# Twelve transposed units a tile instead of fourteen in a fused DLRM tower on one Trainium2 core

### Which function is being tuned?

```python
e = jnp.stack([tbl_0[ids[:, 0]], ..., tbl_31[ids[:, 31]]], axis=1)   # 1024 x 32 x 64, f32
II, JJ = np.triu_indices(32, k=1)
z = jnp.sum(e, axis=-1)
outer = jnp.einsum('bpd,pde,bpe->bp', e[:, II, :], kernels, e[:, JJ, :])
h = jnp.concatenate([z, outer, dense_ctx], axis=1)                   # 1024 x 544
h = jnp.maximum(h @ W_top1 + b_top1, 0.0)                            # 544 x 512
h = jnp.maximum(h @ W_top2 + b_top2, 0.0)                            # 512 x 256
y = h @ W_top3
```

### Which lines change?

Two squares, (2, 8) and (5, 12), become upright units. A tile then has 19 S units and 12 T units instead of 17 and 14: 304 pairs to be summed along the free axis instead of 272, and 6 groups for TensorE instead of 7. The features that are transposed for layer 1 are 320 columns instead of 288, still three blocks. The tables of orders and shares are new for every tile:

| per tile, by tables | before | after |
|---|---|---|
| sessions of group sums | 4 | tile 0: 2, tile 1: 3, others: 2 |
| ScalarE's pairs, tiles 0 / 1 / 2 / 3 / 4 to 6 / 7 | 160 / 174 / 174 / 174 / 159 / 157 | 192 / 163 / 179 / 168 / 166 / 149 |
| units (pairs) with GpSimd's add, tiles 2 / 3 / 4 to 6 / 7 | 0 / 0 / 6 (71) / 7 (80) | 2 (11) / 5 (46) / 5 (47) / 8 (93) |

```diff
-R_SLOTS = 6
-T_SLOTS = 8
+R_SLOTS = 7
+T_SLOTS = 7
...
-SUMMED_SQUARES = [(11, 12), (10, 12), (7, 8), (6, 8), (5, 8), (4, 8), (3, 4), (2, 4), (1, 4), (0, 4)]
+SUMMED_SQUARES = [(11, 12), (10, 12), (7, 8), (6, 8), (5, 8), (4, 8), (3, 4), (2, 4), (1, 4), (0, 4), (2, 8), (5, 12)]
...
-FIRST = {'kinds': None, 'within': 16, 'act': [3, 9, 16, 7, 6, 13, 16, 12, 0, 12, 16, 12, 14, 16, 1, 0, 7], 'pool': (), 'folds': ((16, 2), (20, 1), (26, 1), (30, 3)), 'z': 2, 'at': {}, 'ahead': {'x': 4.5, 'h': 0, 'l1': 3.0, 'l2': 6.25, 'l3': 2.0, 'fold': 4.0, 'x0': 2.25, 'x1': 4.75}}
-EARLY = {'kinds': 'STSTSSTTSTTSSSTSTTSSSTTTTSTSSSS', 'within': 10, 'act': [12, 12, 13, 16, 7, 3, 14, 11, 8, 10, 12, 10, 14, 9, 0, 14, 9], 'pool': (), 'folds': ((6, 1), (11, 1), (20, 1), (30, 4)), 'z': 2, 'at': {'h': 7, 'l1a': 13, 'l1b': 16, 'l2': 24}, 'ahead': {'x': 3.5, 'h': 3.75, 'l1': 0.25, 'l2': 1.5, 'l3': 4.25, 'fold': 0.5, 'x0': 3.25, 'x1': 1.25}}
-LATER = {'kinds': 'STTSTTTSSSSSTTSSSSSTTTSSTTSTSTS', 'within': 1, 'act': [16, 16, 16, 16, 0, 1, 4, 7, 6, 11, 14, 11, 16, 7, 0, 3, 15], 'pool': (4, 5, 8, 9, 13, 14), 'folds': ((7, 1), (10, 1), (24, 1), (30, 4)), 'z': 3, 'at': {'h': 10, 'l1a': 13, 'l1b': 17, 'l2': 21}, 'ahead': {'x': 2.0, 'h': 6.5, 'l1': 2.25, 'l2': 1.75, 'l3': 2.0, 'fold': 5.5, 'x0': 6.5, 'x1': 1.75}}
...
-SCHEDULES = [FIRST] + [EARLY] * 3 + [LATER] * 3 + [FINAL]
-X_AT = {1: (0, 1, 6, 13), 2: (-11, -6, 6, 13), 3: (-6, 0)}
-POOL_LAG = 3
-POOL_GATHERS = 8
+FIRST = {'kinds': None, 'within': 18, 'act': [16, 11, 9, 6, 10, 11, 14, 16, 6, 4, 5, 10, 14, 16, 16, 7, 3, 16, 2], 'pool': (), 'folds': ((19, 3), (29, 3)), 'z': 1, 'at': {}, 'ahead': {'x': 5.5, 'h': 4.75, 'l1': 4.5, 'l2': 3.5, 'l3': 5.5, 'fold': 2.0, 'x1': 7, 'x0': 1.75}}
+SECOND = {'kinds': 'STSSTSSTTSSSTSSTTSSSSSSTSTTTTSS', 'within': 14, 'act': [0, 16, 15, 10, 16, 3, 14, 14, 5, 3, 10, 14, 12, 0, 11, 0, 10, 7, 3], 'pool': (), 'folds': ((21, 1), (25, 3), (30, 2)), 'z': 2, 'at': {'h': 7, 'l1a': 11, 'l1b': 17, 'l2': 26}, 'ahead': {'x': 6.0, 'h': 4.5, 'l1': 5.25, 'l2': 4.75, 'l3': 4.5, 'fold': 2.25, 'x1': 0.75, 'x0': 6.5}}
...
+LATER = {'kinds': 'TSTSSSTSTSSTTSSSTSTSTTSSSSTSTSS', 'within': 2, 'act': [10, 12, 5, 16, 13, 15, 11, 0, 7, 7, 12, 2, 12, 7, 1, 2, 8, 10, 16], 'pool': (0, 2, 13, 14, 17), 'folds': ((16, 3), (30, 3)), 'z': 1, 'at': {'h': 7, 'l1a': 12, 'l1b': 20, 'l2': 24}, 'ahead': {'x': 6.0, 'h': 4.5, 'l1': 4.5, 'l2': 4.5, 'l3': 6.75, 'fold': 1.0, 'x1': 1.5, 'x0': 3.5}}
...
+SCHEDULES = [FIRST, SECOND, THIRD, FOURTH] + [LATER] * 3 + [FINAL]
+X_AT = {1: (-5, 0, 6, 12), 2: (-9, -5, 0, 3), 3: (-6, 0)}
+POOL_LAG = 5
+POOL_GATHERS = 6
```

More of the change, by code:

```diff
@@ L89 @@
-LATER = {'kinds': 'STTSTTTSSSSSTTSSSSSTTTSSTTSTSTS', 'within': 1, 'act': [16, 16, 16, 16, 0, 1, 4, 7, 6, 11, 14, 11, 16, 7, 0, 3, 15], 'pool': (4, 5, 8, 9, 13, 14), 'folds': ((7, 1), (10, 1), (24, 1), (30, 4)), 'z': 3, 'at': {'h': 10, 'l1a': 13, 'l1b': 17, 'l2': 21}, 'ahead': {'x': 2.0, 'h': 6.5, 'l1': 2.25, 'l2': 1.75, 'l3': 2.0, 'fold': 5.5, 'x0': 6.5, 'x1': 1.75}}
-FINAL = {'kinds': 'TSTSSTTTSSSSSTTSSSSTSTTSTTSTSTS', 'within': 2, 'act': [12, 16, 13, 3, 4, 8, 10, 16, 2, 0, 16, 16, 16, 16, 5, 1, 3], 'pool': (3, 4, 5, 6, 8, 9, 14), 'folds': ((7, 1), (10, 1), (26, 1), (30, 4)), 'z': 0, 'at': {'h': 10, 'l1a': 13, 'l1b': 17, 'l2': 21}, 'ahead': {'x': 6.25, 'h': 5.75, 'l1': 4.25, 'l2': 0, 'l3': 3.0, 'fold': 5.0, 'x0': 6.75, 'x1': 1.25}}
@@ new lines @@
+THIRD = {'kinds': 'SSSTSTTTTSTSSSTSSSSTTSTSTSSTSSS', 'within': 5, 'act': [12, 10, 10, 4, 11, 10, 12, 10, 15, 14, 10, 7, 0, 12, 4, 11, 0, 13, 14], 'pool': (2, 4), 'folds': ((20, 3), (30, 3)), 'z': 1, 'at': {'h': 7, 'l1a': 15, 'l1b': 16, 'l2': 24}, 'ahead': {'x': 2.5, 'h': 3.75, 'l1': 1.5, 'l2': 3.0, 'l3': 3.75, 'fold': 1.5, 'x1': 3.25, 'x0': 5.0}}
+FOURTH = {'kinds': 'TTTTSSSTSSSSSTSSTTSTTSSSSTSSTSS', 'within': 0, 'act': [9, 16, 3, 16, 12, 15, 13, 1, 6, 0, 12, 11, 8, 8, 0, 3, 10, 10, 15], 'pool': (0, 2, 10, 14, 17), 'folds': ((16, 3), (30, 3)), 'z': 1, 'at': {'h': 6, 'l1a': 12, 'l1b': 19, 'l2': 24}, 'ahead': {'x': 2.25, 'h': 5.25, 'l1': 2.0, 'l2': 4.75, 'l3': 4.25, 'fold': 0, 'x1': 1.75, 'x0': 3.75}}
@@ new lines @@
+LATER = {'kinds': 'TSTSSSTSTSSTTSSSTSTSTTSSSSTSTSS', 'within': 2, 'act': [10, 12, 5, 16, 13, 15, 11, 0, 7, 7, 12, 2, 12, 7, 1, 2, 8, 10, 16], 'pool': (0, 2, 13, 14, 17), 'folds': ((16, 3), (30, 3)), 'z': 1, 'at': {'h': 7, 'l1a': 12, 'l1b': 20, 'l2': 24}, 'ahead': {'x': 6.0, 'h': 4.5, 'l1': 4.5, 'l2': 4.5, 'l3': 6.75, 'fold': 1.0, 'x1': 1.5, 'x0': 3.5}}
+FINAL = {'kinds': 'STTSSSTTTTSSSSSSSSSTSTSSSTTTTSS', 'within': 14, 'act': [6, 9, 16, 11, 0, 0, 7, 7, 13, 4, 16, 16, 0, 15, 13, 6, 3, 0, 7], 'pool': (0, 1, 4, 5, 9, 12, 14, 16), 'folds': ((16, 3), (30, 3)), 'z': 1, 'at': {'h': 6, 'l1a': 10, 'l1b': 19, 'l2': 26}, 'ahead': {'x': 1.75, 'h': 4.75, 'l1': 1.25, 'l2': 3.25, 'l3': 2.75, 'fold': 0, 'x1': 1.75, 'x0': 4.5}}
```

### What did one profiled run look like?

How to read it: one execution, slowest core, us unless ns; L and a number is a source line. 1 busy time by engine, 2 the same in 40 slices (tenths; PEclk the granted TensorE clock), 3 DMA queues, 4 the chain that set the end, 5 groups by cost and what they waited for, 6 DMA issues and landing times.

```text
span 410.2 us, 13250 instructions
## 1 busy us (share of the span) xinstructions
PE 380.9 (93%) x4685; PEld 286.1 (70%) x4685; DVE 342.7 (84%) x363; ACT 349.2 (85%) x2715; POOL 267.7 (65%) x287
## 2 busy tenths in 40 slices
PE   0387998999998999999999999999999999999997
PEld 0155766678866787568868787767778787677766
DVE  0158998988999889997889999899989999888982
ACT  0257996998899988999979998889899998899982
POOL 5777777777777777777776587778777875022000
PEclk9999899999999999999999999999999999999999
DMA  4576841111111111111111011111111530000000
GB/s 103 155 253 181 302 145 30 28 28 27 29 31 28 28 27 30 29 28 28 29 30 28 13 25 24 25 29 22 28 21 29 21 28 18 4 2 0 2 2 2
DMA packets 15061, 19.41 MB, mean 47 GB/s; under 512 B 7954, under 2 KB 7955, under 8 KB 14868
## 3 DMA queue, kind: packets, MB, share of 16 engines
q0 software_dynamic: 8192, 8.40, 11.8%
q1 hardware_dynamic: 6804, 10.17, 7.5%
HBM read 18.55 MB, written 0.00 MB: 45 GB/s over the span
## 4 chain that ended last, share of the span: by engine, by line
PE 78%; POOL 5%; ACT 5%; DVE 5%; issue 4%; DMA 2%; DVEq 0%
PE y L545 27%; PE y L533 22%; PE acc L565 11%; PE bank L583 8%; POOL x L474 5%; ACT prod L795 4%; PE bank L590 3%; DVE prod L751 2%; PE acc L576 2%; PE y L514 2%; DVE prod_t L730 1%; DMA x<-in_tbl_dram,ids_sb 1%; DVE h_in L711 1%; PE y L583 1%; PE bank L597 1%
## 5 line engine op out<-in xcount | busy, mean ns | idle before, releaser
L795 ACT ACTIVATE prod<-prod 128x64 f32<-128x64 f32 x1316 | 314.3, 242 | 4.8 <-DVE prod L751 4.8
L474 POOL DMA_INDIRECT x<-in_tbl_dram,ids_sb x256 | 242.3, 946 | 77.1 <-issue 73.5
L795 ACT ACTIVATION_READ_ACCUMULATOR prod<-prod 128x1 f32 x1316 | 247.8, 188 | 0.0
L751 DVE TENSOR_TENSOR prod<-y,x 128x1024 f32<-128x1024 f32 x112 | 133.9, 1217 | 38.9 <-PE y L545 38.4
L545 PE MATMUL y<-k_sb,xt 64*128 64x512 f32 (+3 forms) x1088 | 150.8, 409 | 3.7 <-ACT xt L808 2.1
L730 DVE TENSOR_TENSOR prod_t<-y,xt 128x1024 f32<-128x1024 f32 x112 | 134.8, 1217 | 15.0 <-PE y L533 14.6
L533 PEld LDWEIGHTS y<-xt,k_sb 64*128 64x128 f32 x1792 | 111.3, 190 | 25.5 <-issue 11.0
L533 PE MATMUL y<-xt,k_sb 64*128 64x128 f32 x1792 | 120.3, 279 | 3.9 <-ACT xt L808 1.6
L545 PEld LDWEIGHTS y<-k_sb,xt 64*128 64x128 f32 x1088 | 81.7, 191 | 34.8 <-issue 15.9
L711 DVE TENSOR_REDUCE h_in<-prod 128x2 f32<-128x128 f32 (+14 forms) x108 | 61.6, 583 | 0.1
L457 POOL TENSOR_TENSOR prod<-prod 128x512 f32<-128x512 f32 (+10 forms) x25 | 24.7, 987 | 48.3 <-DVE prod L751 47.0
(11 more groups left out here) (43 smaller groups left out, 62.9 us busy)
## 6 DMA issues: line engine op xcount, KB each, us to landing
k_sb<-in_L_rec_kernels_dram SPq DMA_DIRECT2D x10, 512.0 KB, 4.1
x<-in_tbl_dram,ids_sb POOLq DMA_INDIRECT x256, 2.4
k_sb<-in_L_rec_kernels_dram SPq DMA_DIRECT2D x11, 256.0 KB, 3.1
w<-in_W_top_dram SPq DMA_DIRECT2D x1, 1280.0 KB
w<-in_W_top_dram SPq DMA_DIRECT2D x1, 512.0 KB
ids_sb<-in_ids_dram SPq DMA_DIRECT2D x1, 128.0 KB, 2.4
h_in<-in_dense_ctx_dram SPq DMA_DIRECT2D x8, 8.0 KB, 2.2
out_dram<-y_col SPq DMA_DIRECT2D x7, 0.5 KB
```

The source lines that it names most:

```text
L474: nc.gpsimd.indirect_dma_start(x[:, t % X_SLOTS, f * DIM:(f + 1) * DIM], None, tables[f], bass.IndirectOffsetOnAxis(ap=ids_sb[:, t, f:f + ...
L751: done = nc.vector.tensor_tensor(made.rearrange("b (n c) -> b n c", n=times), ys[:, :].rearrange("b (n c) -> b n c", n=times), other.to_br ...
L795: done = nc.scalar.activation(cols, cols, ACT.Copy, accum_out=h_in[:, t % 2, at:at + 1])
```

### How long did it take before?

| | before |
|---|---|
| time, median of 3 runs | 411.26 us (410.38 to 412.08) |
| profiled execution, time / span | 412.07 / 410.2 us |
| TensorE (PE) busy | 380.9 us, 93% |
| ScalarE (ACT) busy | 349.2 us, 85% |
| VectorE (DVE) busy | 342.7 us, 84% |
| GpSimd (POOL) busy | 267.7 us, 65% |
| group sums of T units on TensorE (line 565), 56 groups | 54.8 us |
| mean granted TensorE clock | 0.996 |

### What was expected?

TensorE bounds later tiles; ScalarE and VectorE hold it back in early ones. Savings: tiles 1 and 2 2.8 us, tile 3 1.6, tiles 4 to 6 1.2, last 0.5, tile 0 nothing; about 6 us, so 405.5 us, between 401 and 411.

### What happened to the run time?

The kernel now needs 1.0% more time.

The changed kernel takes 416.2 us (median of 4 runs, 413.9 to 416.9) against 411.1 us: ratio 1.0101, interval 1.0063 to 1.0140. It is slower; 405.5 us had been forecast. A second set of 4 runs gave 417.1 us and 1.0152 (1.0101 to 1.0202); the median of all eight is 416.3 us. The profiled execution is the shortest of the eight (413.9 us, span 412.1 us), so its trace shows less of the loss than the median has.

A forecast was written before the change was run, and what follows sets the result against it.

The forecast's parts named there:

- strongest other way: VectorE, at 98% of its tile, runs with gaps; each tile takes 47.3 us or more, kernel 414 us; chance of slower 0.13.
- TensorE alone would need 45.1 us a later tile: Later tiles: one group of 0.9 us and about two session entries of 0.1 us less, some 45.1 instead of 46.2 us.
- how much of it comes back: Later tiles: all three engines need 44 to 45 us; 0.4 of TensorE's 1.1 us comes back, 45.8 us a tile.
- Its sum for VectorE: Later tiles: changed pairs and reductions add about 2.8 us, so VectorE's 42 us a tile become 44.8.
- The same step in tiles 1 and 2: Tiles 1 and 2: ScalarE's changed pairs and GpSimd's adds give 47.8 us each, 2.8 us saved together.
- Tile 3 came as forecast: Tile 3: 46.3 us instead of 47.9, 1.6 us saved.
- tile 0 too: Tile 0: gives nothing, its group less standing against 32 pairs more on ScalarE.
- a backlog of ScalarE from tile 0: Part of the strongest other way: tile 0 passes on ScalarE's backlog of 7.7 us.
- TensorE bounds the later tiles: Later tiles before the change: TensorE busy 50.98 of 51 us, VectorE 45.62, ScalarE 45.91.

### Why was the prediction wrong?

**Direction and size.** It forecast 405.5 us, faster by 1.4%; the kernel became slower, 416.2 us against 411.1 (ratio 1.0101, 1.0063 to 1.0140). It had named slower as the strongest other way, at 414 us, with a chance of 0.13.

**The main cause.** The change redid the order of the units, the places at which TensorE sums its groups and the places of the transposes, and it is the new tables, not the new load, that cost the gain. TensorE's busy time fell from 380.9 to 372.7 us, but its matmuls' waits for VectorE grew by as much, from 3.8 to 12.3 us. With VectorE's 223 added pairs and ScalarE's added 58 pairs both left out of the changed kernel, it still took 414.3 us (ratio 1.0071, 1.0049 to 1.0092); that is 3.2 us over the kernel before, with a group a tile less on TensorE, 5.8 us less on ScalarE and 1.6 us more on VectorE. How much places alone can do was shown in the kernel before: its three single groups put into one session, with not one instruction more, took 431.5 us instead of 411.5 (1.0471, 1.0437 to 1.0506). The traces suggest why: where no group or layer stands between units, TensorE makes most of them in 0.9 to 1.0 us, VectorE starts a product every 1.13 us or later, the three PSUM slots bridge that for a few units only, and then TensorE stops.

**What makes it slower, and not only no faster.** The waits for VectorE eat the 8.2 us; they do not by themselves add to the time. By the traces the rest stands in two tiles. In tile 2 the last transposes of the gathered rows were moved from place 13 to place 3 of the tile. Their last rows land at 124.5 us, and in seven of eight traces with the new tables TensorE waited there, for 1.4 to 3.3 us; the kernel before uses these rows at 135.8 us and never waits. Tile 2 took 50.1 us instead of 48.8. In tile 6 the two traces of the changed kernel took 46.9 and 47.9 us instead of 45.9, and the four variants with reductions, ScalarE's sums or products cut 48.3 to 52.0. No run put the transposes, or the order of the gathers and of GpSimd's adds, back alone, so this part is read from the traces and not shown by a run.

**The step "TensorE alone would need 45.1 us a later tile": about right.** In tiles 4, 5 and 6 of the changed kernel TensorE was busy for 45.1, 45.4 and 45.5 us.

**The step that failed: how much of it comes back.** The prediction compared totals: VectorE at 44.8 us and ScalarE at 44 us a tile, both under 45.1, and gave back 0.4 of 1.1 us by feel. Its sum for VectorE was off: 49 full pairs more, 24 halved ones fewer and 5 reductions more come to 3.2 us by its own prices and not 2.8, which would have put VectorE level with TensorE; measured were 2.4 to 2.5. The totals came out near: VectorE was busy 44.4 us in tiles 5 and 6, ScalarE 43.7 and 44.1. But it is not the total that TensorE waits for. With 223 pairs of reductions taken from VectorE (13.6 us of its busy time) the kernel stayed at 416.0 us; with 13.8 us taken from ScalarE, at 416.5; with 16.6 us taken from the products, which TensorE does wait for, it took 412.0. Tiles 4 to 6 took 46.2, 46.5 and 46.9 us instead of 45.8, where the kernel before took 46.1, 46.2 and 45.9.

**The same step in tiles 1 and 2, the larger miss.** Forecast: 2.8 us saved, since ScalarE's pairs fall from 174 to 163 in tile 1 and GpSimd's adds start in tile 2. Traced: 2.2 us lost, 51.3 us instead of 50.4 for tile 1 and 50.1 instead of 48.8 for tile 2. In tile 1 TensorE waited 2.4 us for VectorE, where before it had waited 0.4 us for VectorE and 1.4 us for ScalarE; relieving ScalarE bought nothing, and with 43 pairs taken from VectorE there the tile took 50.6 us. In tile 2 the sum had no term for the wait for gathered rows, and that wait swallows whatever tiles 0 and 1 gain: with both loads left out tile 1 ended at 116.9 us (117.5 before the change), TensorE waited 3.3 us for the rows, and tile 2 ended at 168.5 us, as late as with the loads in (168.3 and 168.7), where the kernel before ended it at 166.3. Tile 3 came as forecast, 2.2 us shorter against 1.6, with GpSimd's adds new in it, and tile 0 too, which ended at 67.3 us instead of 67.1.

**What the loads are worth.** The sum of the other way, 414 us, blamed load, waits for GpSimd's adds and a backlog of ScalarE from tile 0. The time came near it, the mechanism only in part: VectorE did run with gaps, busy 44.4 of 46.5 us in tile 5, but it waited for GpSimd's adds for 0 and 1.1 us in the two traces of the changed kernel, its later tiles took 46.2 to 47.9 us and not 47.3 or more each, and leaving out 32 of ScalarE's pairs in tile 0 moved that tile's end by 0.3 us. Each load alone was worth nothing measurable, both together 2 us of 416.3; since the wait in tile 2 hides what they cost in the tiles ahead of it, the loads may be worth more in an order without that wait.

**What TensorE's time is worth.** That TensorE bounds the later tiles of the old order was right: with 0.45 us a tile taken from it there, and nothing else touched, a later tile fell by 0.47 us and the kernel to 408.5 us (0.9939, 0.9908 to 0.9969). A group less without a new order was not tried, since the units must be summed somewhere.

**Two readings with the Trainium skill.** Its page "Perfetto Trace Analysis", section "Optimization Strategy", says that in kernels with several regimes, where the most-contended engine changes over time, performance may be improved by interleaving them. The kernel before with its single groups put into one session agrees, if the group sums and the units are taken as such regimes: less interleaved, it took 431.5 us, 20 us more. The changed kernel with its groups spread out again took 425.1 us instead of 416.3, which shows that spreading alone is not enough. The Trainium skill's page "TensorEngine Tiling (Array Packing)", section "Key Properties", says that a change of tiling mode drains TensorE. The traces are in line with it: a group in a session takes 0.90 us, one alone between units 1.00 us, so fewer sessions save only 0.1 us each; that the 0.1 us is this drain was not isolated.

**What stays open.** The tables were not put back one by one: the rings of 7 slots, the order of the units, the places of sessions, layers and transposes, and the order of GpSimd's gathers and adds changed together, and apart from the places of sessions none was tried alone. Nor is the gap between the traced run (413.9 us) and the median of eight (416.3 us) accounted for: stretches at half the clock and losses in tile 6 may be parts of it.

### What carries over to other kernels?

When three engines stand within 3% of each other, as here, totals can mislead: before forecasting that one engine's saving comes back, walk one tile of the trace, mark each stretch between the pieces that only this engine does, and compare the two rates there, buffers included. A piece of work of the bounding engine can be free filler where it stands, covering the follower's time; moving or removing it changes where the engine waits, not only how much it does. A piece that needs a transfer can be moved forward only as far as the transfer has landed; look up that time ahead of the forecast, since a wait there also hides what other changes gain ahead of it. And when a change is a new order and a new load at once, run the new order with the old load first.

### What did the runs show of the hardware?

A pause of TensorE and ScalarE together that no semaphore explains came in three of the traces, and a stop of VectorE of about 4 us in two more. GpSimd's adds stand between its gathers; in the changed order the last three gathers of tile 7 were issued at 345.8, 348.1 and 349.4 us, behind an add that had waited 3.08 us, where the kernel before had issued its last at 343.4. In the run with ScalarE's pairs left out the same gathers stand 0.4 us earlier; after them TensorE and ScalarE stopped, VectorE about 1 us later, and TensorE was then granted half its clock (1.2 of 2.4 GHz). Busy time by stretch of that run (PE, PEld, DVE, ACT, POOL, then the granted clock and the DMA share):

```profile
351.00:352.00 1.00, 0.80 (x14) 0.23 (x7) 1.00 (x2) 0.99 (x9) 0.00 (x0) 1.00 0.18 18
352.00:353.00 1.00, 0.00 (x0) 0.00 (x0) 0.82 (x2) 0.00 (x0) 0.00 (x0) 1.00 0.03 8
353.00:354.00 1.00, 0.06 (x1) 0.00 (x0) 0.00 (x0) 0.08 (x1) 0.00 (x0) 0.94 0.01 2
354.00:356.00 2.00, 2.00 (x20) 1.74 (x23) 1.78 (x2) 1.60 (x13) 0.60 (x1) 0.50 0.00 0
```

The timeline shows where each engine took up its work again, in the middle of a session and of a unit's sums:

```profile
353.92 0.20 ACT L827 ACTIVATION_READ_ACCUMULATOR prod<-prod 128x1 f32 x1 [1.93 <-issue]
353.94 1.01 PE L593 MATMUL acc<-prod_t,picks 128*32 128x256 f32 x5 [2.14 <-issue]
```

From place 30 of tile 6 to that of tile 7 this run took 50.6 us, where the traced run of the changed kernel, with the same late gathers and no pause, took 46.3. The runs with both cuts (1.78 us) and with spread groups and both cuts (2.40 us) paused at the same session. In the one with VectorE's pairs left out VectorE stood for 3.99 us up to 327.99 us, followed by about 7 us at or near half the clock; in the one with narrower products it stood for 3.95 us up to 326.94, and at the same product for 1.20 and 2.24 us in the two traces of the changed kernel. The kernel before's trace has no such stop, though its DMA engines were busier there (a share of 1.25 from 324 to 327 us). Why these pauses come is open: that late transfers bring them on is a guess from their order in time, and a run with the gathers moved earlier was not made.

The other surprise was how little of a matmul's instruction count is time: 7 of a group's 8 matmuls were worth 0.45 of its 0.9 us.
